# Two attentions and two feed-forwards on one core: order of the piece copies, reciprocals, norms and gates

## What was changed

In attention a, the copy of a finished weight piece out of its bank (`keep_piece` of the second piece of a step) moves ahead of `high_keys`, and `log_gate` moves from the end of the step with r = 1 into the step with r = 2, where `split_gates` now stands behind the copy of the queries on ScalarE and behind `rotate` on GpSimd. VectorE's `row_sums(s, (2, 3))` moves ahead of the norm and the turned queries of its step. In the opening, the projections of queries 0 and 1 come one step sooner, the loads of batches 2 and 3 later, and the statistics of tiles 8 to 15 are spread over seven steps. The norm of attention b is now made with its weights, so that the statistics, deviations and inverses of two of its three batches are worked out in the feed-forward; those of the last follow in step 1 of attention b. The turns of the next batch are spaced over the step in a new order. From `("q", 10)` on the projections of attention b go round three banks instead of two, and its results then use one bank instead of two.

The same replacement of `if has(s + 2)` by a loop over `projected(s)`, of `turn[use] - 1` by `free_at[use]` and of `b_o[s % 2]` by `result(s)` at further places is left out below.

```diff
...
@@ -303,6 +304,9 @@
                     if b == B - 1 and m < 4 and not last:
                         opening.high(ac, 0, m)
+                    if b > 1 and m == 2 * TPB + 1 and not last:
+                        ac.preload_act_table_set(TABLE)
+                        opening.norm.deviations(ac, b - 2)
 
@@ -343,6 +347,13 @@
                         if m == 4:
                             opening.columns(ve, b_n)
+                    if b > 1 and not last:
+                        n, t = (b - 2) * TPB, m - TPB - 1
+                        if 0 <= t < TPB:
+                            ve.wait_ge(s_add.sem, s_add.at(b - 1, t))
+                            opening.norm.statistics(ve, n + t, x_tile(g, n + TPB + t))
+                        elif m == FC - 1:
+                            opening.norm.inverse(ve, b - 2)
                 add(B - 1)
@@ -401,6 +412,10 @@
             return 0 <= n < S
 
+        def projected(s):
+
+            return {-3: [0], -2: [1], -1: []}.get(s, [s + 2] if has(s + 2) else [])
+
         def part(s):
@@ -427,7 +442,7 @@
         for s in STEPS:
             k, r = part(s)
-            uses += [("q", s + 2)] if has(s + 2) else []
+            uses += [("q", m) for m in projected(s)]
             uses += [("kv", k, 2 * r + c) for c in range(2)] if r in (0, 1) else []
@@ -586,9 +601,13 @@
                 for n, (to, name) in enumerate(((cos[:, :, :], "c_cos"), (sin[:, :, :], "c_sin"), (keep[:, :], "c_keep"))):
                     sp.dma_start(to, a[name]).then_inc(s_con[3 + n].sem, 16)
-                for b in range(1, B):
+
+                def fetch_batch(b):
                     sp.dma_start(x_view(b * TPB, (b + 1) * TPB), x_in[b].rearrange("(t p) d -> p t d", p=P)
                                  ).then_inc(s_x[TPB + b - 1].sem, 16)
+
+                fetch_batch(1)
+
                 def fetch_piece(i):
@@ -628,6 +647,8 @@
                         sp.wait_ge(norm.s_lo.sem, norm.s_lo.at(tile))
                         sp.dma_start(xt_dram[tile], f32(xs[:, u_turn[u] % RING, :])).then_inc(s_out[tile].sem, 16)
+                    if u in (("q", 0), ("q", 1)):
+                        fetch_batch(2 + u[1])
                     if u[0] == "q":
@@ -707,15 +728,18 @@
                     if has(s):
                         normalise(s, (2, 3))
-                    if r == 2:
+                    if s == -3:
                         split_gates(k)
-                    if has(s + 2):
-                        rotate(s + 2)
+                        rotate_keys(k)
+                    for m in projected(s):
+                        rotate(m)
+                    if r == 2 and s > -3:
+                        split_gates(k)
                     if has(s):
                         split_diag(s)
                     if has(s + 1):
                         normalise(s + 1, (0, 1))
-                    if r == 2:
+                    if r == 2 and s > -3:
                         rotate_keys(k)
@@ -903,8 +927,8 @@
                         if share(s) > 1:
                             turn_past(s, 1)
-                    if has(s + 2):
-                        project_q(s + 2)
+                    for m in projected(s):
+                        project_q(m)
                     if has(s):
@@ -1126,14 +1150,15 @@
                         turn_probs(s, 1)
                     if r == 2:
-                        split_gates(k)
+                        log_gate(k)
                     if r == 3:
                         gate_sums(k)
-                    if s == -2:
-                        norm.deviations(ac, 2)
-                        norm.deviations(ac, 3)
-                    if has(s + 2):
-                        copy_q(s + 2)
+                    if s in (0, 4):
+                        norm.deviations(ac, 2 + s // 4)
+                    for m in projected(s):
+                        copy_q(m)
+                    if r == 2:
+                        split_gates(k)
                     split_weights(s, 1)
@@ -1163,8 +1188,8 @@
                     if has(s + 1) and r != 3:
                         turn_gated(s + 1)
-                    if has(s + 2):
-                        exp_q(s + 2)
+                    if s == -3 or s > -2 and has(s + 2):
+                        exp_q(max(s + 2, 0))
                     split_weights(s, 3)
@@ -1177,11 +1202,10 @@
                     if r == 1:
                         copy_kv(k, 1)
-                        log_gate(k)
+                    if (s, 1) in z_made:
+                        keep_piece(z_made[s, 1])
                     if r == 3:
                         high_keys(k)
-                    if (s, 1) in z_made:
-                        keep_piece(z_made[s, 1])
                     split_weights(s, 4)
@@ -1330,9 +1354,9 @@
                     ve.tensor_tensor(x, x, b_q[:, :], ALU.add).then_inc(s_add.sem)
 
-                def measure(q):
-                    ve.wait_ge(s_x[TPB + q - 1].sem, 16)
-                    for t in range(q * TPB, q * TPB + TPB):
+                def measure(tiles):
+                    for t in tiles:
+                        ve.wait_ge(s_x[TPB + t // TPB - 1].sem, 16)
                         norm.statistics(ve, t, x_tile(g, t))
@@ -1382,13 +1406,13 @@
                     k, r = part(s)
                     tile = s + 7
+                    if has(s):
+                        row_sums(s, (2, 3))
                     if 0 <= tile < TILES and tile % TPB == 0:
                         norm.inverse(ve, tile // TPB)
                         norm.normalise(ve, tile, x_tile(g, tile))
                     if has(s + 1):
                         turn_queries(s + 1)
-                    if has(s):
-                        row_sums(s, (2, 3))
                     if has(s - 1):
...
@@ -1455,12 +1479,8 @@
                     if has(s + 1):
                         maxima(s + 1, (2, 3))
-                    if s == -4:
-                        measure(2)
                     if r == 1:
                         values(k, 1)
-                    if s == -3:
-                        measure(3)
                     if r == 2:
@@ -1479,7 +1499,9 @@
                         constants()
                     if s == -5:
-                        measure(1)
+                        measure(range(TPB, 2 * TPB))
+                    if -3 <= s < 4:
+                        measure({-3: (8,), -2: (9, 10), -1: (11,)}.get(s, (12 + s,)))
         ph.over()
@@ -1510,6 +1532,8 @@
         self.s_bcol = ph.tally("bcol", [()])
 
+        self.norm = Norm(ph, g.eps, TILES - TPB, xn=self.sc[:, :].rearrange("p (i d) -> p i d", i=2))
+
     def half(self, h):
@@ -1584,11 +1608,12 @@
         pt = ph.both("pt", [P, TPB, TOK])
         o2 = ph.both("o2", [P, PAIR, TOK])
-        b_pj, b_sc, b_t, b_o = g.banks[0:2], g.banks[2:4], g.banks[4:6], g.banks[6:8]
+
+        b_pj, b_sc, b_t, b_o = g.banks[0:2] + g.banks[7:8], g.banks[2:4], g.banks[4:6], g.banks[6:8]
 
 
         xn = pair.sc[:, :].rearrange("p (i d) -> p i d", i=2)
-        norm, norm_out = Norm(ph, g.eps, TILES - TPB, xn=xn), Norm(ph, g.eps, TPB, xn=xn, name="out")
+        norm, norm_out = pair.norm, Norm(ph, g.eps, TPB, xn=xn, name="out")
 
@@ -1604,7 +1629,12 @@
                 uses += [("v", p + 1, 0, i) for i in range(2)] if p + 1 < PASSES else []
                 uses += [("o", p, B - 1, t) for t in range(TPB)]
-        turn = {u: i for i, u in enumerate(uses)}
+
+        first = ("q", STEPS + 2)
+        where, free_at, last = {}, {}, {}
+        for i, u in enumerate(uses):
+            n = i % 2 if i < uses.index(first) else (i - uses.index(first) + 2) % 3
+            where[u], free_at[u], last[n] = n, last.get(n, 0), i + 1
 
@@ -1622,7 +1652,10 @@
 
         def bank(use):
-            return b_pj[turn[use] % 2]
+            return b_pj[where[use]]
+
+        def result(s):
+            return b_o[s % 2 if s <= STEPS else 0]
 
@@ -1676,7 +1709,9 @@
                     n = "qk".index(which)
                     w = pair.split(n)
-                    pe.wait_ge(s_pj.sem, max(turn[use] - 1, 0))
+                    pe.wait_ge(s_pj.sem, free_at[use])
+                    if use == first:
+                        pe.wait_ge(s_olo.sem, s_olo.at(STEPS - 1))
                     pe.wait_ge(s_wlo_qk.sem, s_wlo_qk.at(p, n))
...
@@ -1718,12 +1753,12 @@
                     if half == 0:
                         pe.wait_ge(s_pj.sem, s_pj.at("v", p, b, 1))
-                        pe.wait_ge(s_olo.sem, s_olo.at(s - 2))
+                        pe.wait_ge(s_olo.sem, s_olo.at(s - 2 if s < STEPS else s - 1))
                         if p == 0 and h == 1 and b + 1 < B:
                             pe.wait_ge(norm.s_lo.sem, norm.s_lo.at((b + 1) * TPB - 1))
                     terms = [y for j in range(TPB) for y in products([x[:, j, h * D:(h + 1) * D] for x in v2],
                                                                      [x[:, j, toks] for x in pt])]
```

(62 more changed lines are left out.)

## What the kernel has to compute

```python
def reference(...):
    x = hidden_states
    x = x + attn_a(_layernorm(x), Wq, Wk, Wv, Wo)
    x = x + ffn(_layernorm(x), w1, w2, w3)
    x = x + attn_b(_layernorm(x), wq_codes, wq_scales, bq, ...)
    x = x + ffn(_layernorm(x), w1, w2, w3)
    return x

def attn_a(h, Wq, Wk, Wv, Wo):            # 16 heads of 128, 4 key/value heads
    q, k, v = h @ Wq, h @ Wk, h @ Wv
    g = k
    ...
    # linear branch
    qs, ks = softmax(q, -1), softmax(k, -1)
    gl = log_sigmoid(g) / 16
    def step(S, inp):
        q_t, k_t, v_t, g_t = inp
        S = S * exp(g_t)[..., None] + k_t[..., None] * v_t[..., None, :]
        return S, einsum('bhk,bhkv->bhv', q_t, S)
    _, o_gla = scan(step, 0, (qs, ks, v, gl))
    # softmax branch, causal, rotated queries and keys
    scores = einsum('bqhd,bkhd->bhqk', rotary(q), rotary(k)) * 128 ** -0.5
    y = softmax(where(causal, scores, min), -1) @ v
    return (0.5 * y + 0.5 * o_gla) @ Wo

def attn_b(h, ...):                       # 16 heads of 128, no mask, weights = codes * scales by block of 32
    q, k, v = h @ wq + bq, h @ wk + bk, h @ wv + bv
    return softmax(q @ k.T / sqrt(128), -1) @ v @ wo + bo

def ffn(x, w1, w2, w3):                   # 512 -> 1408 -> 512, weights made ternary
    q = lambda w: clip(round(w / (mean(abs(w)) + 1e-8)), -1, 1)
    return (sigmoid(x @ q(w1).T) * (x @ q(w2).T)) @ q(w3).T
```

## Baseline

| | before |
|---|---|
| median of three executions | 2877.34 us |
| the profiled execution | 2881.04 us |
| its span | 2878.9 us |
| TensorE busy | 2754.0 us (96%) |
| VectorE busy | 1881.4 us (65%) |
| ScalarE busy | 1368.7 us (48%) |
| GpSimd busy | 804.5 us (28%) |

### Its profile

The page is one execution under the profiler, slowest core; times in us unless marked ns, Lnnn a source line. Parts: engine busy times, 40 slices in busy tenths (PEclk is TensorE's granted clock), DMA queues, the critical chain, the costliest instruction groups (busy, mean ns, idle before and its releaser), DMA issues. The chain is left out here.

```text
span 2878.9 us, 44940 instructions
## 1 busy us (share of the span) xinstructions
PE 2754.0 (96%) x15401; PEld 2345.9 (81%) x15401; DVE 1881.4 (65%) x3749; ACT 1368.7 (48%) x3341; POOL 804.5 (28%) x725
## 2 busy tenths in 40 slices
PE   6899999999999998999889999999999999999999
PEld 5788788778878887887778888888888888887887
DVE  6777777777777784445666667666666666674442
ACT  4666666666656663333334444444444444443332
POOL 3455666666666651100112101010101020000000
PEclk8999999999999999999989999999999999999999
DMA  5233222322232204100003101110101020002000
GB/s 200 94 118 135 96 96 85 114 88 89 96 110 103 81 19 142 31 1 0 1 8 77 35 23 38 23 38 23 38 15 45 2 58 1 1 12 110 15 15 30
DMA packets 94017, 165.99 MB, mean 58 GB/s; under 512 B 10161, under 2 KB 50657, under 8 KB 93793
## 3 DMA queue, kind: packets, MB, share of 16 engines
q1 hardware_dynamic: 93792, 163.12, 17.9%
HBM read 141.85 MB, written 21.23 MB: 57 GB/s over the span
## 5 line engine op out<-in xcount | busy, mean ns | idle before, releaser
L1559 POOL TENSOR_TENSOR ab_w_lo<-ab_w_raw,ab_w_hi 128x1024 fp32r<-128x1024 f32 x16 | 40.3, 2517 | 920.2 <-ACT ab_w_hi L1554 920.2
L1832 ACT ACTIVATE ab_prob<-psum,ab_ng 128x512 f32<-128x512 f32 x256 | 176.4, 689 | 229.2 <-DVE ab_ng L1925 225.9
L678 POOL TENSOR_SCALAR aa_prob<-aa_prob,aa_ri 128x128 f32<-128x128 f32 (+3 forms) x256 | 152.7, 608 | 230.0 <-DVE aa_ri L1281 230.0
L322 DVE TENSOR_TENSOR ffn_hid<-ffn_gate,psum 128x512 f32<-128x512 f32 x88 | 60.6, 688 | 212.6 <-PE psum L85 208.9
L1065 ACT ACTIVATE aa_prob<-psum,aa_mx 128x128 f32<-128x128 f32 (+3 forms) x256 | 132.3, 523 | 125.3 <-DVE aa_mx L1275 125.1
L1939 DVE TENSOR_TENSOR ab_pt_lo<-psum,ab_pt_hi 128x512 fp32r<-128x512 f32 x256 | 164.4, 683 | 37.4 <-ACT ab_pt_hi L1838 37.2
L85 PE MATMUL psum<-g_xt_hi,aa_xs 128*128 128x512 f32 x512 | 180.4, 413 | 3.7 <-DVE g_xt_lo L1196 2.7
L1922 DVE TENSOR_REDUCE ab_mx<-psum 128x1 f32<-128x512 f32 x256 | 175.7, 687 | 0.3 <-DVE ab_ng L1925 0.3
L1838 ACT ACTIVATE ab_pt_hi<-psum 128x512 fp32r<-128x512 f32 x256 | 139.1, 596 | 64.3 <-PE psum L1712 64.2
L85 PE MATMUL psum<-ab_xt_hi,ab_w_hi 128*128 128x512 f32 x384 | 153.2, 399 | 4.5 <-DVE ab_xt_lo L165 4.5
L85 PE MATMUL psum<-ab_xt_lo,ab_w_hi 128*128 128x512 f32 x384 | 152.7, 398 | 0.0
(11 more groups left out here) (314 smaller groups left out, 9264.7 us busy)
## 6 DMA issues: line engine op xcount, KB each, us to landing
aa_xs<-xt_dram SPq DMA_DIRECT2D x112, 512.0 KB, 4.2
aa_z_raw<-in_w SPq DMA_DIRECT2D x66, 256.0 KB, 3.8
w_dram<-g_w SPq DMA_DIRECT2D x33, 256.0 KB, 2.9
xt_dram<-aa_xs SPq DMA_DIRECT2D x16, 512.0 KB, 3.9
wt_a<-w_dram SPq DMA_DIRECT2D x6, 768.0 KB, 11.8
wt_b<-w_dram SPq DMA_DIRECT2D x6, 768.0 KB, 11.7
aa_stage<-in_Wo SPq DMA_DIRECT2D x16, 256.0 KB, 2.7
ab_w_raw<-in_wq_codes SPq DMA_DIRECT2D x8, 512.0 KB, 3.4
```

The source lines that it names most:

```text
L322: ve.tensor_tensor(hid[:, i % 2, :], gate[:, i % 2, :], x_bank(i, 1), ALU.mult).then_inc(s_hid.sem)
L678: po.tensor_scalar(prob[:, h, 0:wide(n)], prob[:, h, 0:wide(n)], ri[:, h:h + 1], 1.0, ALU.mult, ALU.mult).then_inc(s_norm.sem)
L1832: ac.activation(prob[:, t % 2, :], b_sc[t % 2][:, :], ACT.Exp, bias=ng[:, t:t + 1], scale=SCALE, accum_out=rs[:, t:t + 1]).then_inc(s_exp.sem)
```

## A guess before measuring

TensorE, busy 2754 of 2879 us, was taken to bound the kernel, so only its idle time and lowered clock could be won back. Terms of 9 + 20 + 6 = 35 us gave 2842 us, between 2820 and 2864 us.

## On the chip

Run time went down by 1.5%.

The changed kernel takes 2833.49 us, the median of four executions (2832.51 to 2835.06), against 2876.74 us for the kernel before, measured beside it (2872.15 to 2877.68). The ratio is 0.9853, with a 95% interval of 0.9836 to 0.987. The profiled execution has a span of 2832.9 us; before it was 2878.9 us, so the two traces differ by 46.0 us.

The account below looks back on a forecast made before the run.

Parts of the forecast that it names:

- the steps of attention a: Steady part of attention a: 9 us from the copy, 3 us from earlier reciprocals, 3 us given back; net gain 9 us.
- the first pass of attention b: Attention b's first steps: 14 of 21.6 us of waits and 5 us of lowered clock come back; gain 19 us.
- the third bank: Attention b's projections: a third bank acts where TensorE is already nearly full; gain 1 us.
- the opening: First 200 us, attention a: less VectorE and DMA work and two earlier query projections should win 6 us.
- these two steps: Attention b's first steps: statistics moved into the feed-forward and turns spaced out, together taking 14 of 21.6 us of waits.
- The clock: Stretches from 1380 to 1520 us: lowered clocks cost about 10 us, of which 5 should come back.
- The copy of the weight piece: Attention a: the copy stands ahead of the gates' logarithm, so 9 of the 14.0 us transpose wait go.
- The give-back: Attention a: the logarithm and GpSimd's later split of the gates move into the next step and cost 3 us.
- The rival: Attention a's 16 steps with gates: a new TensorE wait of 2.5 us each costs 40 us; chance of slower 0.03.
- The earlier reciprocals: Attention a: they take 3 us off the 6.3 us wait for GpSimd's normalised probabilities.
- the prediction's other side: New waits in attention a cost 40 us, attention b's single result bank 2 us, against 35 us: 2884 us; slower 0.03.

## Looking back

### Why the prediction was right, and which of its terms were not

**The outcome.** The prediction was 2842 us, 35 us less than before, within 2820 to 2864 us; the kernel took 2833.5 us, 43 us less, and 46.0 us less by the two traces. The direction, the place of the largest gain and the range held. Of the four terms three were too small and one had the wrong sign: +9 us was taken for the steps of attention a, +19 for the first pass of attention b, +1 for the third bank and +6 for the opening, and 15.3, 24.8, 6.8 and -0.9 us were measured. That the prediction came out within 9 us is partly luck: the three terms were 18 us too small together, and the opening, 7 us worse than taken, hid part of that. The mechanism of the first two terms was right; that of the other two was not.

**The main cause: attention b's first pass, 24.8 of 46.0 us.** In this pass the next batch's tiles are normalised, transposed and split while attention works on the batch before. The kernel before waited 9.3 us for a normalised tile, 4.9 us for the low keys and 7.4 us for the low part of a transposed tile. Its TensorE was busy for 153.5 us and idle for 22.7 us of the 176.2 us; after the change the same 843 matmuls were busy for 141.0 us, with 10.4 us idle. The change moves the statistics of two batches into the feed-forward, where TensorE was busy for the whole 180 us of a stretch with VectorE at 76.6 us, and spreads the transposes over the step. The prediction counted these two steps as one.

With the early norms alone the pass won 10.1 us; with the new places of the transposes alone it lost 3.3 us, because TensorE then stood up to 8.8 us at a transpose whose statistics VectorE had still to make; with the whole change it won 24.8 us. The idle time is where the two need each other: it fell by 4.0 us with the early norms alone, rose by 9.1 us with the new places alone, and fell by 12.3 us in the changed kernel. An early transpose is worth something only if its input is already there.

One part is not separated: the change also works out the last batch's statistics some 65 us sooner in the pass than the run with the early norms alone, and no run had that by itself. The size of the gain repeated nearly: in four more kernels with the same first pass it took 152.4 to 153.9 us, which is 22.3 to 23.8 us less than before.

**The clock was half of it, and the prediction took too little.** Of the 24.8 us, 12.5 us are busy time, with the same matmuls. Before, TensorE was busy for 25.7 us of this pass while the granted clock was 0.50, which at half speed loses some 13 us; after, no part of the pass was at that level. The coarser reckoning from whole stretches gives a little less: five stretches of 20 us between 1380 and 1520 us had a granted clock of 0.83 to 0.91, and busy time times what was missing to 1.00 comes to 10.7 us (14.86 x 0.14 + 16.75 x 0.11 + 13.82 x 0.17 + 15.47 x 0.09 + 18.02 x 0.17). The prediction let 5 us of this come back. After, every stretch of this pass stood at 1.00, so in this trace all of it did. In the four other kernels with the same first pass TensorE was busy at 0.50 for 3.3 to 6.5 us, and for 142.3 to 143.7 us in all instead of 141.0 us, so a little of it can stay lost. The waits of TensorE that the trace lists for the pass fell from 25.4 to 13.3 us, which is the other half.

Each part of the change by itself brought back about half of the busy time. With the early norms alone TensorE was busy for 147.4 us, 11.2 us of them at 0.50, and the clock still fell to 0.84 and 0.89 in two stretches. With the new places alone it was busy for 147.7 us, 14.4 us of them at 0.50; the clock stood at 0.50 for 27.3 us there, as long as before, but nearly half of that was idle time, where it costs nothing.

With the new places alone, the stretch of 20 us that holds a wait of 8.8 us had a clock of 0.74. The Trainium skill, "TensorE: Matmul & The Clock Gate", "What's actually happening", says that the throttled state is the default and activity releases it; the trace agrees, since the matmuls behind that wait ran at 0.50, 0.43 us apart instead of 0.23 us, and the next 20 us, busy for 17.4 us, stood at 1.00 again.

**The copy of the weight piece: right, and larger.** The transposes of the next step take the bank that holds the piece, and waited 14.0 us in 11 places for ScalarE to copy it out. The prediction took 9 of the 14.0 us as won and 3 us as given back, since the gates' logarithm now delays the next step: 6 us. With the logarithm alone put back ahead of the copy, the 14.0 us of waits came back, while the wait for the low gated queries fell from 3.4 to 0.7 us and one of 1.4 us for the exponentials went: 14.0 less 4.1 us is 9.9 us. The steps of attention a then took 1021.5 us instead of the 1011.2 to 1013.4 us of four kernels with the early copy, which is 8.1 to 10.3 us. The give-back was thus sized about right (4.1 us for 3 us), and the wait for the piece too small. The rival, a new wait of 2.5 us in each of 16 steps, did not come: the two waits that the later logarithm makes are 4.1 us in all.

**The earlier reciprocals: 3 us taken, not isolated.** With the copy put back late the steps of attention a took 1021.5 us, against 1023.7 to 1026.9 us in three kernels with all of these steps as before, so 2 to 5 us are left for the reciprocals and GpSimd's new order together. The wait for GpSimd's normalised probabilities fell from 6.3 to 4.0 us, with the copy late as well. The reciprocals were not run alone, and the three traces with these steps as before differ by 3.2 us, so only that wait speaks for them. By the same spread the 15.3 us of the measured pair are at the upper end: between any kernel with the old steps and any with the new ones lie 10.3 to 15.7 us.

**The third bank: 1 us taken, 6.8 us measured.** The prediction read a TensorE that was busy for 597.96 of 600 us as one with nothing to win. With two banks, an output projection waits until the one before the last has been added to the residual. These are its matmuls in the kernel before (start us, length us):

```profile
2097.64 0.40 PE L85 MATMUL psum<-ab_w_lo,ab_o_hi 128*128 128x512 f32 x1
2097.87 0.39 PE L85 MATMUL psum<-ab_w_hi,ab_o_lo 128*128 128x512 f32 x1
2098.20 0.47 PE L85 MATMUL psum<-ab_w_hi,ab_o_hi 128*128 128x512 f32 x1
2098.51 0.39 PE L85 MATMUL psum<-ab_w_lo,ab_o_hi 128*128 128x512 f32 x1
```

and this is the addition, on VectorE:

```profile
2097.42 0.68 DVE L1955 TENSOR_TENSOR g_x_res<-g_x_res,psum 128x512 f32<-128x512 f32 x1
```

The addition ends at 2098.10 us and the next group starts at 2098.20 us. The matmuls start 0.33 and 0.31 us apart there, and 0.23 us elsewhere, so 0.18 us are lost; but each is drawn 0.39 us or longer and reaches into the next, so the trace counts no idle time. Such a place stands in the later passes once a batch, so 24 times in six passes, which at 0.18 us makes 4.3 of the 4.6 us won there. Counted in the traces, the late starts of output projections in these passes come to 4.9 us before, 4.8 us with two banks put back in the changed kernel, and 0.3 us after. After, the same projection goes on at 0.23 to 0.24 us. Six passes took 903.2 us before, 898.6 us after and 902.9 us with two banks put back, and what follows them 427.9, 425.7 and 427.9 us. The 2 us that the prediction's other side charged for the single result bank were not measured apart; the 6.8 us are what the two bank changes make together. The Trainium skill, "Perfetto Trace Analysis" (at its head), warns that matmul busy time is a bad metric because matmuls are pipelined; this is a case of it.

**The opening: the step that failed.** The prediction let 6 us come from less VectorE and DMA work and two earlier query projections in the opening of attention a. The work there did not get less: between 30 and 60 us VectorE was busy for 21.00 us instead of 20.09 us, and the DMA engines moved 169 GB/s instead of 105 GB/s. Nor did TensorE idle less: in the first 200 us it idled 42.2 us instead of 37.1 us. Its largest wait there, for the first normalised tiles, stayed (11.3 us before, 10.9 us after), and a new one of 8.0 us for the low half of the first queries came, 6.6 us of it at once. Between 30 and 60 us TensorE was busy for 17.98 us instead of 24.32 us, and the clock of 0.72 was as low as before.

The first result of attention a came 0.9 us later than before (80.8 and 79.9 us), and TensorE's 800th matmul 3.1 us later. On one chip, two kernels with the old opening needed 75.1 and 76.2 us to the first result and two with the new one 83.2 and 85.7 us (the last with the gates' logarithm put back sooner), with the 800th matmul 8.8 to 10.4 us later; on another the old opening needed 80.7 us, and the new one, with VectorE making the low half of the first queries sooner, 82.0 us, with the 800th matmul 3.3 us later. So the new opening costs some 3 to 10 us up to the 800th matmul, and its price depends on the chip or the execution: each of these figures is of one traced execution. The new wait is not what it costs: with its 6.6 us cut to 1.6 us by that sooner low half the first result still came after 82.0 us. Which of the moved parts (projections, loads, statistics) makes the opening longer is open; only that they do so together is shown.

### What to carry to other kernels

Before idle time on the busiest engine is priced, its clock in the same stretch is worth a look: here the lowered clock was worth nearly as much as the waits. Inputs made early and consumers spread out each brought about half of the busy time lost to it back, but the idle time went only when both were put in: spread alone, the consumers waited longer. A busy share near 100% on a pipelined engine does not say that it is full; the distances between starts of like instructions do. An in-order copy that frees a shared bank belongs ahead of work whose result is not wanted until the next step.

### What the runs showed of the hardware

The time to the first result of attention a was not the same for the same opening in different runs, some of them on different chips: 76.2 to 80.7 us with that of the kernel before and 80.8 to 83.2 us with the new one. The steps behind it, more than ten times as long, repeated within 2.2 us (1011.2 to 1013.4 us with the early copy) and 3.2 us (1023.7 to 1026.9 us in the old form). In one run the granted clock was 0.50, the lower of its two levels (1.2 GHz), over a whole stretch of 10 us (50 to 60 us), behind one of 10 us in which TensorE was busy for 5.25 us, although it was then busy for 7.09 us. In the same stretch of the changed kernel it was 0.69, and TensorE was busy for 7.87 us with 50 matmuls instead of 32. A low clock fills the time with the same work, so a busy share there is not a sign of progress: behind the wait of 8.8 us, at a clock of 0.50, matmuls of 512 columns were drawn 0.63 us long and started 0.43 us apart, against 0.39 and 0.23 us at 1.00.
